# Sums of quantized weights piece by piece, contiguous weight pieces, and a ring of six half-size operands, in an attention and FFN layer

## The diff under test

Four things change together.

1. The four sums of gate and up pieces (VectorE) and of down pieces (GpSimd) are made one per quantized piece, not all four behind the last piece. GpSimd's drains between its sums become waits on its own semaphore `g_ts`. The stores of the sums go out with the next group's pieces.
2. The host lays `wqkvT` out as six contiguous blocks of 128x4096, and gate and up so that each piece of 128x1024 is contiguous. The first three attention blocks are loaded ahead of the first layernorm scales. The strip in SBUF that held three gate and up chunks interleaved becomes three separate chunks.
3. The ring of down operands has six slots of 128x2048 in place of three of 128x4096, with 28 loads per pair in place of 14, and TensorE signals every fourth matmul in place of every eighth.
4. The order changes in places: `DN_FILL` in its last two rows; the loads of the output rows stand behind all eight transposes; the first `add_out` stands behind `s2_sum` in the next quarter; the first ring loads of a pair stand at the end of the turn also for the first pair; and the rounding and sums for the second pair are made in other places.

```diff
-DN_FILL = (..., (0, 0, 0, 6, 8, 8, 8), (8, 7, 7, 7, 7, 7, 7))
+DN_FILL = (..., (0, 0, 5, 7, 7, 7, 8), (6, 6, 6, 7, 7, 7, 7))
...
-            return (wuT_h, wgT_h)[r % 2][m * 128:(m + 1) * 128, qd * 1024:(qd + 1) * 1024]
+            return (wuT_h, wgT_h)[r % 2][qd, m * 128:(m + 1) * 128, :]
...
-        ring = [at(f"ring{i}", [128, 4096], FP8, (42 + 4 * i) * KB) for i in range(3)]
+        ring = [at(f"ring{i}", [128, 2048], FP8, ROFF[i] * KB) for i in range(6)]
...
-                    for i in range(1, 4):
+                    for i in range(1, 8):
                         hq_transpose(p - 1, i)
                     load_out(p - 1, 0)
                     load_out(p - 1, 1)
-                    for i in range(4, 8):
-                        hq_transpose(p - 1, i)
...
-                if r == 3:
-                    g.wait_ge(SM["v_tq"], i + 1)
-                    (two stores of tq)
-                if r == 5:
-                    down_sums(i)
-                    g.wait_ge(SM["g_td"], i + 1)
-                    (store of tqd)
+                if i >= 1:
+                    down_sum(i - 1, r)
+                if p == NQ - 1:
+                    for r in range(5):
+                        down_sum(i, r)
...
+                if step == 0:
+                    gate_up_store(i)
+                    if i >= 1:
+                        g.wait_ge(SM["s_tqd"], 16 * i)
+                    g.tensor_tensor(t1, b12, b11, ALU.subtract, saturate=False).then_inc(SM["g_ts"], 1)
+                if step == 1:
+                    g.tensor_tensor(t3, b22, b12, ALU.subtract, saturate=False).then_inc(SM["g_ts"], 1)
+                if step == 2:
+                    g.wait_ge(SM["g_ts"], 4 * i + 1)
+                    g.tensor_tensor(t2, b22, t1, ALU.subtract, saturate=False).then_inc(SM["g_ts"], 1)
+                if step == 3:
+                    g.wait_ge(SM["g_ts"], 4 * i + 3)
+                    g.tensor_tensor(nt4, b21, t2, ALU.subtract, saturate=False).then_inc(SM["g_ts"], 1)
+                if step == 4:
+                    g.wait_ge(SM["g_ts"], 4 * i + 4)
+                    (store of tqd)
...
-            load_wqkv(0)
+            for j in range(3):
+                load_wqkv(j)
             for s in range(NSUB):
                 rstd_first(s)
...
-                w = 14 * j + h
-                if w >= 3:
-                    g.wait_ge(SM["t_dh"], w - 2)
+                w = 28 * j + h
+                if w >= 6:
+                    g.wait_ge(SM["t_dh"], w - 5)
...
-                    if m % 8 == 7:
+                    if m % 4 == 3:
                         ins.then_inc(SM["t_dh"], 1)
...
-                if p % 6 == 3:
-                    weight_sums(p // 6)
+                weight_sum(p // 6, p % 6)
...
+                if r == 2:
+                    TT(t1, g1, u1, ALU.subtract, saturate=False).then_inc(SM["v_tq"], 1)
+                if r == 3:
+                    TT(t3, g2, g1, ALU.subtract, saturate=False).then_inc(SM["v_tq"], 1)
+                if r == 4:
+                    TT(t2, g2, t1, ALU.subtract, saturate=False).then_inc(SM["v_tq"], 1)
+                if r == 5:
+                    TT(nt4, u2, t2, ALU.subtract, saturate=False).then_inc(SM["v_tq"], 1)
...
                 if u == 2 and p >= 1:
                     s2_sum(j)
+                    add_out(j, 0)
...
                 if u == 1 and p >= 1:
-                    add_out(j, 0)
                     s1_sum(j)
```

More of the change, by code:

```diff
@@ L131, in build_nc @@
             "s_stg0", "s_stg1", *[f"s_qo{i}" for i in range(8)], "s_tq", "s_tqd",
-            *[f"s_wc{c}" for c in range(8)], *[f"s_rw{i}" for i in range(3)],
+            *[f"s_wc{c}" for c in range(8)], *[f"s_rw{i}" for i in range(6)],
             "s_xb", "s_rl0", "s_rl1", "s_out0", "s_out1",
@@ L179, in build_nc @@
         lns = at("lns", [128, 64], F32, 216 * KB + 896)
-        wstrip = at("wstrip", [128, 7 * 6144], FP8, 0)
-        wsolid = {c: at(f"wsolid{c}", [128, 7 * 2048], FP8, o * KB) for c, o in ((0, 151), (4, 82), (5, 68), (6, 54), (7, 100))}
-        ring = [at(f"ring{i}", [128, 4096], FP8, (42 + 4 * i) * KB) for i in range(3)]
+        COFF = (151, 0, 16, 32, 82, 68, 54, 100)
+        wgu = [at(f"wgu{c}", [128, 7 * 2048], FP8, COFF[c] * KB) for c in range(8)]
+        ROFF = (46, 48, 50, 52, 142, 209)
+        ring = [at(f"ring{i}", [128, 2048], FP8, ROFF[i] * KB) for i in range(6)]
         xnb = at("xnb", [128, D], F32, 96 * KB)
@@ L190, in build_nc @@
         m16 = [[at(f"mh{u}_{b}", [128, D], F16, MOFF[u][b] * KB) for b in range(2)] for u in range(4)]
-        xk1 = [at(f"xk1_{i}", [128, D], F16, (144, 142)[i] * KB) for i in range(2)]
-        xk0 = [at(f"xk0_{i}", [128, D], F16, (146, 209)[i] * KB) for i in range(2)]
+        xk1 = [at(f"xk1_{i}", [128, D], F16, (144, 14)[i] * KB) for i in range(2)]
+        xk0 = [at(f"xk0_{i}", [128, D], F16, (146, 30)[i] * KB) for i in range(2)]
         xS = [at(f"xS_{i}", [128, 1536], F16, (148, 211)[i] * KB) for i in range(2)]
@@ L398, in quant_store, with down_sum @@
                     stage_load(NQ + p + 2)
-                if r == 3:
-                    g.wait_ge(SM["v_tq"], i + 1)
[L401 to L404, removed]
-                if r == 5:
-                    down_sums(i)
-                    g.wait_ge(SM["g_td"], i + 1)
-                    g.dma_start(out=wdn_h[3:7, :, i, :].rearrange("o p f -> p o f"),
-                                in_=tqd[:].rearrange("p (o f) -> p o f", o=4)).then_inc(SM["s_tqd"], 16)
-            def down_sums(i):
+                if i >= 1:
[3 more added lines that the diff above has]
+                        down_sum(i, r)
+            def down_sum(i, step):
                 top, low = q8[(6 * i + 4) % 8], q8[(6 * i + 5) % 8]
@@ new lines, in down_sum, with gate_up_store @@
+                if step == 4:
+                    g.wait_ge(SM["g_ts"], 4 * i + 4)
+                    g.dma_start(out=wdn_h[3:7, :, i, :].rearrange("o p f -> p o f"),
+                                in_=tqd[:].rearrange("p (o f) -> p o f", o=4)).then_inc(SM["s_tqd"], 16)
+            def gate_up_store(i):
+                m, qd = i % 4, i // 4
+                g.wait_ge(SM["v_tq"], 4 * i + 4)
+                for c in range(2):
+                    g.dma_start(out=wgu_h[2 * qd + c, :, 3:7, m, :],
+                                in_=tq[:].rearrange("p (o c f) -> p c o f", o=4, c=2)[:, c, :, :]
+                                ).then_inc(SM["s_tq"], 16)
@@ L441, in gpsimd_body @@
             g.drain()
-            load_wqkv(0)
+            for j in range(3):
+                load_wqkv(j)
             for s in range(NSUB):
                 rstd_first(s)
-            for j in range(1, 6):
-                if j == 5 and nt > 1:
-                    rstd(1)
+            for j in range(3, 6):
                 load_wqkv(j)
@@ L453, in gpsimd_body @@
                 g.dma_start(out=c_bias[row:row + 1, :], in_=bproj_h).then_inc(SM["s_bias"], 16)
+            if nt > 1:
+                rstd(1)
             stage_load(0)
@@ L477, in load_ring @@
             def load_ring(j, h):
-                w = 14 * j + h
-                if w >= 3:
-                    g.wait_ge(SM["t_dh"], w - 2)
-                g.dma_start(out=ring[w % 3][:],
-                            in_=wdn_h[DN_OPERAND[h // 2], :, 8 * (h % 2):8 * (h % 2) + 8, :].rearrange("p m f -> p (m f)")
-                            ).then_inc(SM[f"s_rw{w % 3}"], 16)
+                w = 28 * j + h
+                if w >= 6:
+                    g.wait_ge(SM["t_dh"], w - 5)
+                g.dma_start(out=ring[w % 6][:],
+                            in_=wdn_h[DN_OPERAND[h // 4], :, 4 * (h % 4):4 * (h % 4) + 4, :].rearrange("p m f -> p (m f)")
+                            ).then_inc(SM[f"s_rw{w % 6}"], 16)
             def h_scale_round(j, i):
@@ L498, in gpsimd_body @@
             g.wait_ge(SM["t_pj"], 4 * nt)
-            for h in range(3):
-                load_ring(0, h)
+            g.wait_ge(SM["s_xo3"], 16 * nt)
             for p in range(npair + 1):
@@ L505, in gpsimd_body @@
                         h_scale_round(j, i)
-                    load_ring(j, 3)
+                    for h in range(6, 8):
+                        load_ring(j, h)
                 if 2 * p + 2 < ntot:
@@ L509, in gpsimd_body @@
                 if p >= 1:
-                    for h in range(4, 7):
+                    for h in range(8, 14):
                         load_ring(j, h)
@@ L514, in gpsimd_body @@
                 if p >= 1:
-                    for h in range(7, 14):
+                    for h in range(14, 28):
                         load_ring(j, h)
-                if 1 <= p < npair:
-                    for h in range(3):
+                if p < npair:
+                    for h in range(6):
                         load_ring(p, h)
@@ L690, in down @@
                     i, m = x // 16, x % 16
-                    w = 14 * j + x // 8
-                    if m % 8 == 0:
```

(49 more changed lines are left out.)

51 lines of the change are left out of this document (17 added, 34 removed).

## The program it belongs to

```
x = x + attn(layernorm(x))          # x: [32, 2048, 1024]
    qkv = xn @ Wqkv.T               # Wqkv: [3072, 1024]
    scores over the 16 heads of one token, softmax, times v, @ Wproj.T + bproj
x = x + ffn(layernorm(x))
    bitlinear(x, w) = act_quant(x) @ weight_quant(w).T
    ffn = bitlinear(silu(bitlinear(x, w_gate)) * bitlinear(x, w_up), w_down)   # inner 4096
weight_quant(w): s = 1/mean|w|;       clip(round(w*s), -1, 1)/s
act_quant(x):    s = 127/max|x| (row); clip(round(x*s), -128, 127)/s
```

## Where the time went without the edit

| | before |
|---|---|
| median of 3 runs | 3842.06 us |
| the profiled execution's own time | 3843.28 us |
| its span (core 3, the slowest) | 3841.7 us |
| spans of the 8 cores | 3784.3 to 3841.7 us |
| TensorE busy, whole span | 3534.2 us (92%) |
| TensorE busy from 100 to 700 us (attention, sums of magnitudes) | 537.39 of 600 us |
| from 700 to 1430 us (attention, quantizing) | 617.64 of 730 us |
| from 1900 to 2800 us (FFN) | 881.29 of 900 us |
| from 3700 us to the end | 107.04 of 142 us |
| VectorE, ScalarE, GpSimd busy, whole span | 2661.2, 1509.2, 914.3 us |

### One profiled run, no edit

How to read it: one execution, slowest core, us unless ns; L and a number is a source line. 1 busy time by engine, 2 the same in 40 slices (tenths; PEclk the granted TensorE clock), 3 DMA queues, 4 the chain that set the end, 5 groups by cost and what they waited for, 6 DMA issues and landing times.

```text
span 3841.7 us, 89088 instructions; the slowest of 8 cores (3784.3 to 3841.7 us)
## 1 busy us (share of the span) xinstructions
PE 3534.2 (92%) x34498; PEld 1960.8 (51%) x34498; DVE 2661.2 (69%) x3545; ACT 1509.2 (39%) x1922; POOL 914.3 (24%) x1186
## 2 busy tenths in 40 slices
PE   6999897888898778999999999999999999999996
PEld 5776675666666643444444444344444444444442
DVE  2443346777777657878778777778878787777773
ACT  2555552332232233443343344334434333433441
POOL 1111112333333202322222232223223222322322
PEclk9999998999899899999999999999999999999998
DMA  9767765555565665776777667767767767777766
GB/s 190 192 184 193 197 187 152 159 159 166 164 183 160 180 207 116 178 181 172 173 190 170 180 181 177 153 178 180 175 181 178 177 172 178 179 175 179 177 174 170
DMA packets 504670, 674.03 MB, mean 175 GB/s; under 512 B 356992, under 2 KB 363392, under 8 KB 503552
## 3 DMA queue, kind: packets, MB, share of 16 engines
q0 software_dynamic: 106928, 366.01, 35.6%
q1 hardware_dynamic: 397328, 302.32, 32.7%
HBM read 501.49 MB, written 89.13 MB: 154 GB/s over the span
## 4 chain that ended last, share of the span: by engine, by line
PE 66%; DMA 13%; DVE 6%; issue 5%; DVEq 4%; POOL 2%; SPq 2%; ACT 1%; POOLq 1%; ACTq 0%
PE pp L681 34%; PE pp L704 17%; PE pp L550 9%; DMA ring<-wdn_scr 5%; PE pp L629 3%; DMA dA<-mh 2%; DMA stage<-wgT 2%; DVE q L1018 2%; DMA stage<-wuT 1%; SPq L269 1%; DVEq L1017 1%; DMA xk<-xnb 1%; PE pp L552 1%; PE pp L532 1%; DMA wqkv_sb<-wqkvT 1%
## 5 line engine op out<-in xcount | busy, mean ns | idle before, releaser
L704 PE MATMUL pp<-ring,dA 128*128 128x512 fp8e4 x3584 | 874.8, 381 | 77.7 <-DMA ring<-wdn_scr 40.0
L550 PE MATMUL pp<-xn_fm,wqkv_sb 128*64 128x256 bf16 x6144 | 767.1, 281 | 34.5 <-issue 18.5
L552 PE MATMUL pp<-xn_fm,wqkv_sb 128*64 128x256 bf16 x6144 | 768.0, 282 | 14.3 <-issue 14.3
L550 PEld LDWEIGHTS pp<-xn_fm,wqkv_sb 128*64 128x64 bf16 x6144 | 665.1, 113 | 95.4 <-issue 68.3
L552 PEld LDWEIGHTS pp<-xn_fm,wqkv_sb 128*64 128x64 bf16 x6144 | 664.9, 113 | 15.2 <-issue 15.0
L681 PE MATMUL pp<-wsolid,xk 128*128 128x512 fp8e4 x2560 | 615.5, 382 | 7.0 <-DMA wsolid<-wgu_scr 4.8
L704 PEld LDWEIGHTS pp<-ring,dA 128*128 128x128 f16 x3584 | 348.6, 98 | 519.8 <-issue 114.7
L482 POOL DMA_DIRECT2D ring<-wdn_scr x448 | 249.6, 557 | 1456.8 <-PE pp L704 1334.4
L681 PE MATMUL pp<-wsolid,xS 128*128 128x512 fp8e4 x1920 | 457.7, 380 | 12.4 <-DVE T L1092 12.4
L681 PEld LDWEIGHTS pp<-wsolid,xk 128*128 128x128 f16 x2560 | 251.5, 98 | 314.0 <-issue 17.0
L1117 DVE SCALAR_TENSOR_TENSOR m<-T,agm,T 128x1024 f32<-128x1024 f32 x256 | 350.0, 1367 | 33.3 <-issue 9.0
(11 more groups left out here) (108 smaller groups left out, 3848.9 us busy)
## 6 DMA issues: line engine op xcount, KB each, us to landing
ring<-wdn_scr POOLq DMA_DIRECT2D x448, 512.0 KB, 5.0
x_ln<-x SPq DMA_DIRECT2D x64, 512.0 KB, 8.5
stage<-wuT POOLq DMA_DIRECT2D x64, 512.0 KB, 6.0
stage<-wgT POOLq DMA_DIRECT2D x64, 512.0 KB, 6.6
x_res<-x SPq DMA_DIRECT2D x64, 512.0 KB, 12.0
stage<-wdT POOLq DMA_DIRECT2D x64, 512.0 KB, 4.7
xnew_scr<-x_res SPq DMA_DIRECT2D x64, 512.0 KB, 6.6
xnb<-xnew_scr SPq DMA_DIRECT2D x64, 512.0 KB, 4.6
```

The lines of the kernel that those rows point to most:

```text
L550: t.matmul(bank[0:64, hh * 256:(hh + 1) * 256], w, xf[:, m * 512:m * 512 + 256], start=(m == 0), stop=(m == 7))
L552: ins = t.matmul(bank[64:128, hh * 256:(hh + 1) * 256], w, xf[:, m * 512 + 256:(m + 1) * 512], start=(m == 0), stop=(m == 7))
L704: ins = t.matmul(P[4 + i % 2][:], rows[i][:, m * 128:(m + 1) * 128], ring[w % 3][:, (m % 8) * 512:(m % 8 + 1) * 512], start=(m == 0 and i ...
```

## Measured

Change in run time: -1.6%.

The change made the kernel faster: the ratio of the times is 0.9844, with a 95% interval of 0.9822 to 0.9867. The times after are 3779.18 to 3784.93 us against 3836.8 to 3844.47 before; executions in which the cores of a die ran at a lower clock are left out of every comparison here. The profiled execution took 3784.93 us, its span 3782.7 us.

A forecast was written before the change was run, and what follows sets the result against it. TensorE was taken to set the end. Quantizing tiles 20, start 8, ring 18, tail 0 and earlier down products minus 4 sum to 42 us, giving 3800 us, 8 times in 10 between 3758 and 3838.

The forecast's parts named there:

- a sum of 42 us: Whole kernel: gains of 20, 8 and 18 us, less 4 us, giving 3800 us.
- Quantizing tiles: Attention tiles while weights are quantized: shorter VectorE delays cut TensorE's waits for ScalarE's copies, 20 of 37 us.
- Tiles 1 to 6: Attention tiles before quantizing: no gain counted; their 90% TensorE busy share served as the comparison.
- The start: Kernel start: contiguous attention weights, three issued early, take most of 12.9 us of waits, a gain of 8 us.
- The ring: Down operand loads: half-size loads land sooner and slots free after four matmuls; 40.0 us of waits fall, gaining 18.
- the earlier down products: FFN third quarter: beginning one product earlier can lengthen the 14.2 us of waits on sums of operands, minus 4 us.
- The tail: Kernel end: same transposes, and output loads behind them hold VectorE there, 0 us.
- The way to slower: FFN pairs: 896 ring issues, smaller packets and earlier products cost 31 pairs 3 us each, near 3890 us; slower 0.10.

## Afterwards

### Why the prediction was right, and where its terms were not

The forecast was 3800 us by a sum of 42 us, and the kernel took about 3782, 60 us less than before. The direction and the place were right: the main cause of the gain lies in the attention tiles, which became 104 us shorter. TensorE's waits there fell from 161 to 85 us (means of the cores) and its busy time by 30 us, through two parts of the change: the contiguous gate and up pieces and the spread sums. That the sum came within 20 us is in part luck. Of its terms the attention tiles from the second on gave 80 us more than forecast; the start up to the second tile gave 20 us less, the steady FFN stretch (third pair to the last) 38 less, and the second pair's start 9 less. Taking back only the contiguous layout of gate and up brought the time to 0.9989 of before (0.9957 to 1.0020); taking back only the spreading of the sums brought it to 0.9948 (0.9914 to 0.9981), with the change as a whole at 0.9844. By the core medians, taking them back one at a time lengthened the span by 47 us (layout) and 37 us (spreading). These two make more than the net gain, because the FFN and the start gave 49 us back. The layout by itself, on the kernel before, brought as much as the whole change: 0.9842 (0.9799 to 0.9885).

**Quantizing tiles, forecast 20 us, measured 74 (709 to 635).** The forecast read TensorE's largest wait there, for ScalarE's copies of the transposed activations, as VectorE running late behind staged pieces and bursts of sums. For the bursts this was right: with them put back alone, that wait was 33.9 us again, against 5.4. For the layout it holds only in small part: on the kernel before, the contiguous layout alone took these waits in tiles 7 to 14 from 37.1 to 30.1 us, and the gaps that the profile puts down to "issue" (no releaser) from 38.3 to 22.7 us (means of the cores). The size was wrong because the room was taken as the difference of two busy shares, 85% against 90%, 37 us. First, busy time is not constant: in these tiles TensorE ran 94.5 us at 1.2 GHz before and 25.6 us after (granted clock 0.5, median of the cores), each time behind idle stretches, and its busy time fell by 20 us at the same work. Second, the yardstick, the tiles before, was slowed by the same strided loads, and its window (100 to 700 us) reached into the quantizing tiles, which begin at 570 us.

**Tiles 1 to 6, forecast nothing, measured 26 us (475 to 449).** Here TensorE seems to have run out of instructions. On the slowest core 20 gaps of over 0.5 us without a releaser (36.8 us) became 7 (16.2 us), and each ended 0.8 to 1.6 us behind a 16 KB packet of the instruction queue. With only the strided layout put back there were 16 gaps (34.4 us), so the layout is the cause; the way from it to the gaps is argued. The 4 KB packets of the software queue took 263 ns on average before, 207 after and 262 with the layout put back; instructions and pieces share the 16 DMA engines. The instruction packets themselves did not become shorter (1.08 us before, 1.15 after). The forecast left the rows that the profile puts down to "issue" unread. The Trainium skill's page "DMA: Bandwidth & Descriptors", section "Latency and other measured facts", says that HBM rows at large power-of-two pitches copy slowly and advises laying tiles out contiguously. It shows pitches from 512 KiB on, with a marked loss only from 2 MiB, and calls the cause an inference. Here the pitch was 16 KB, which it does not cover; the trace agrees with the advice (263 to 207 ns).

**The start, forecast a gain of 8 us, measured a loss of 12 by the second attention tile.** The waits for attention weights did vanish (10.1 us before, mean of the cores). But the three weight blocks issued early delayed the 128-token blocks of x that everything waits for: the second one was read at 28.70 us and not at 12.73. With the early loads put back behind the first layernorm scales it was read at 17.57 us, and 9 of the 12 us returned. The step that failed counted a wait that ends sooner and not what the earlier transfer takes from others.

**The ring, forecast a gain of 18 us, and the earlier down products, forecast a loss of 4; together the FFN's steady stretch lost 24 us (2160 to 2184).** The loss was the term that was mis-sized: with the old rows of `DN_FILL` alone put back the stretch took 2127 us, so that beginning one product earlier cost 57 us. Of these it lost 35 us to waits for `add_out`, which the same change had put behind the sum, 13 us to waits for the ring (means of the cores), and none to the sums that the forecast named. No run moved `add_out` back by itself, so its share stays open. Without the earlier products the ring and the order of loads and adds are worth 32 us. The forecast had the ring's waits fall because a half-size load lands sooner and its slot comes free sooner. They fell by only a quarter in the change as it stands, 40.0 to 30.0 us, and to 11.5 us with the old rows. Of the 30.0 us 29.3 stand before one load, which GpSimd issues behind a layernorm scale that waits for VectorE; the load itself landed 3.4 to 5.2 us after its issue. That order of GpSimd's program, not the size of a load, set these waits. The finer ring by itself is no gain: with the old order of output loads and adds, and the old rows, its waits were 5.7 us, but the stretch took 2309 us. The transposes that stand behind the output loads landed late there, and TensorE waited 148 us (mean of the cores) for the sums of their results. Why the finer ring makes them later stays open.

**The tail, forecast 0, became 4 us shorter; the second pair's start, not in the forecast, 9 us longer.** In the tail, where the output loads now stand behind all transposes, TensorE waited 12.5 us for transposes in place of 19.3 (mean of the cores). The 9 us are seen wherever the new places of the second pair's rounding and sums are kept, and not in the kernel before with the layout alone; TensorE waits 9.8 us there for `x_sums`, the sums of that pair's inputs. Neither was isolated by a run of its own.

**The way to slower.** The forecast's strongest way to a slower kernel was twice as many ring issues and smaller packets, together with the earlier products. The issues had room: 896 of 0.555 us are 496 us of GpSimd's time, and it stood idle for 1109.5 us before them. The DMA packets did not become smaller: 504,167 against 504,670 in all. The part that named the earlier down products was the one that cost time.

### What to carry to other kernels

Cut the two traces at points of the program and not at fixed times; a net gain of 61 us was here 104 won and 49 given back, from different causes. Read "issue" waits of TensorE against the packets of the instruction queue before you call a stage full: here 72 packets of instructions in tiles 1 to 6 came through the same DMA engines as the data. Before you make a load smaller, look at when it is issued: nearly all the waits for the ring stood before a load that was issued late. When you move work forward, check each thing that it waits for: products begun one product (1.7 us) earlier, with `add_out` moved later, cost 57 us, where the finer ring and its new order won 32.

### What the runs showed of the hardware that was not expected

TensorE stood still for want of instructions, as its gaps are read above, in a stage in which almost nothing else made it wait: 20 gaps, 36.8 us, in 477 us on the slowest core. The Trainium skill's page "Runtime: NRT & Kernel Launch", section "Instruction fetch mechanics", says that an engine's instructions are refilled in 16 KiB blocks by a DMA queue and that the cost is mostly hidden. The trace agrees with the blocks (packets of 16,384 bytes), and does not agree that the cost is hidden here, with the DMA engines 67% busy (100 to 700 us, before): the gaps are 8% of the stage. The 4 KB packets of the staging loads took 263 ns on average while gate and up pieces lay at a row pitch of 16 KB, and 207 ns with these contiguous (tiles 1 to 6, slowest core, with all eight reading the same weights). And half a ring load (256 KB in place of 512) lands after 4.5 us in place of 5.0: halving the size of a load took a tenth off its time to landing.
